# Weights of the first layer by one row gather and a trip through DRAM; the last layers spread over three tiles

## The edit

Three things. w0 becomes a gather of 32 rows (w0r) with 1 added on the diagonal by VectorE, a write to DRAM and four transfers into a w0bd that GpSimd has zeroed; the added diagonal takes the place of the transposes of x that were accumulated under each mix. The loads of wo, w3 and ball are issued before the trip of w2, and the diagonal of w2 moves from GpSimd to VectorE. GpSimd starts the quads sooner, with the gather of bnd behind the first of them. In the loop x2_out stays with tile n - 2, the adapters and the output go to tile n - 3, keys(n + 1) are transposed after the products with v, and o_mixed has a bank of its own. The counts of filler matmuls change from 14, 20 and 8 to 36, 18 and 6.

```diff
-        O_BANK, Y_BANK, X_BANK = 4, 6, 7
+        O_BANK, OM_BANK, Y_BANK, X_BANK = 4, 5, 6, 7
 ...
-        names = ("ints consts fdata wqkv wo w3 ball msd msp i0 it tw dg qi bi bndg kvs w2g w2i w2s w2dl w2bd w2dd "
+        names = ("ints consts fdata wqkv wo w3 ball msd msp it tw dg qi bi bndg kvs w0g w0i w0s w0l w2g w2i w2s w2dl w2bd w2dd "
 ...
-                 "qtp qte ktp kte sp smn ex pt ob on omp ome x2p x2d yap yae yp ye dch").split()
+                 "w3i qtp qte ktp kte sp smn ex pt ob on omp ome x2p x2d yap yae yp ye dch").split()
 ...
-        w0_sem = [sem(f"w0_{i}") for i in range(NT)]
 ...
                 sp.dma_start(xs[:, half_of(half), :], x_rows[:, half_of(half), :]).then_inc(x_sem[half], 16)
+            sp.wait_ge(S["w0i"], 1)
+            sp.dma_start(w0_b, w0r[:, :]).then_inc(S["w0s"], 16)
+            sp.wait_ge(S["msp"], 1)
+            sp.wait_ge(S["w0s"], 16)
+            w0_of = w0_b.rearrange("(i b) (c d) -> b c i d", b=BPT, c=T)
+            for b in range(BPT):
+                rows = slice(32 * b, 32 * b + 32)
+                sp.dma_start(w0bd[rows, :, rows], w0_of[b]).then_inc(S["w0l"], 16)
+            sp.dma_start(wo_sb[:, :, :], wo).then_inc(S["wo"], 16)
+            sp.dma_start(w3_sb[:, :, :], w3).then_inc(S["w3"], 16)
+            sp.dma_start(ball_sb[:, :], ball).then_inc(S["ball"], 16)
             sp.wait_ge(S["w2i"], 1)
 ...
-            def load_w0(i):
-                gather(w0bd[:, i, :], w0, i0[:, i:i + 1], w0_sem[i])
-
 ...
 
+            nc.gpsimd.memset(w0bd[:, :, :], 0.0).then_inc(S["msp"], 1)
             nc.gpsimd.memset(w2dd[:, :, :], 0.0).then_inc(S["msp"], 1)
+            pool.wait_ge(S["ints"], 16)
+            gather(w0r[:, :], w0, I("subjb")[0:B], S["w0g"])
             pool.wait_ge(S["it"], 1)
             gather(tw[:, :], table12, it[:, 0:1], S["tw"])
-            pool.wait_ge(S["i0"], 1)
-            for i in range(NT):
-                load_w0(i)
             gather(w2r[:, :], w2, I("condb")[0:B], S["w2g"])
+            pool.wait_ge(S["qi"], 1)
+            load_quads(0)
             pool.wait_ge(S["bi"], 1)
             gather(bnd[:, :], kv, bidx[:, 0:1], S["bndg"])
-            pool.wait_ge(S["qi"], 1)
-            load_quads(0)
-            pool.wait_ge(S["w2g"], 16)
-            nc.gpsimd.tensor_scalar(over(w2r[:, :], 0, (T + 1, T)), over(w2r[:, :], 0, (T + 1, T)), 1.0, None, ALU.add)\
-                .then_inc(S["w2i"], 1)
             for i in range(1, NT):
 ...
                     x2a_out(i - 1)
-                if i == 4:
-                    root(2)
             x2a_out(NT - 1)
-            act.wait_ge(S["msp"], 1)
+            root(2)
+            act.wait_ge(S["msp"], 2)
             for k in range(BPT):
 ...
                 act.wait_ge(S["omp"], m + 1)
-                acopy(om[:, :, :, :, :].rearrange("p k b h t -> p (k b h t)"), ps[Y_BANK][:, OM_AT:OM_AT + 256])\
+                acopy(om[:, :, :, :, :].rearrange("p k b h t -> p (k b h t)"), ps[OM_BANK][:, OM_AT:OM_AT + 256])\
                     .then_inc(S["ome"], 1)
 ...
             kt_out(0)
-            for n in range(NT + 2):
-                m = n - 2
+            for n in range(NT + 4):
+                if n >= 4:
+                    y_evacuated(n - 4)
                 for h in range(H):
 ...
                         exponential(n, h)
-                    if h == 0 and m >= 0:
-                        om_evacuated(m)
+                    if h == 1 and 0 <= n - 2 < NT:
+                        om_evacuated(n - 2)
                 if n + 1 < NT:
                     kt_out(n + 1)
-                if m >= 0:
-                    y_evacuated(m)
 
 ...
+            dve.wait_ge(S["w0g"], 16)
+            v.tensor_scalar(over(w0r[:, :], 0, (T + 1, T)), over(w0r[:, :], 0, (T + 1, T)), 1.0, None, ALU.add)\
+                .then_inc(S["w0i"], 1)
 ...
+
+            dve.wait_ge(S["w2g"], 16)
+            v.tensor_scalar(over(w2r[:, :], 0, (T + 1, T)), over(w2r[:, :], 0, (T + 1, T)), 1.0, None, ALU.add)\
+                .then_inc(S["w2i"], 1)
 ...
 
-            for n in range(NT + 2):
-                m = n - 2
+            for n in range(NT + 3):
                 if n < NT:
                     minima(n)
+                if 0 <= n - 3:
+                    adapters_masked(n - 3)
                 if n == 0:
 ...
                     transposes(n, 0)
-                if m >= 0:
-                    x2_added(m)
-                if n < NT:
                     transposes(n, 1)
-                if m >= 0:
-                    adapters_masked(m)
                 if n == 0:
 ...
                     masks(slice(2, NT))
-                    v.tensor_scalar(m3[:, :], I("adapt"), C("aid"), fd[:, 64:65], ALU.is_equal, ALU.mult)
                 if n == 1:
                     rope(3, (4, 5))
-                    dve.wait_ge(S["w3"], 16)
-                    for c in range(2):
-                        ins = v.tensor_tensor(w3_sb[:, c, c * P:(c + 1) * P], w3_sb[:, c, c * P:(c + 1) * P], ident,
-                                              ALU.add)
-                    link(ins)
                 if 1 <= n <= NT:
 ...
                                       ps[X_BANK - c][:, 0:512]).then_inc(S["qte"], 2)
+                    v.tensor_scalar(m3[:, :], I("adapt"), C("aid"), fd[:, 64:65], ALU.is_equal, ALU.mult)
+                    dve.wait_ge(S["w3"], 16)
+                    for c in range(2):
+                        v.tensor_tensor(w3_sb[:, c, c * P:(c + 1) * P], w3_sb[:, c, c * P:(c + 1) * P], ident, ALU.add)\
+                            .then_inc(S["w3i"], 1)
+                if 0 <= n - 2 < NT:
+                    x2_added(n - 2)
 
 ...
 
-            def x_transpose(i):
-                if i % HT == 0:
-                    pe.wait_ge(x_sem[i // HT], 16)
+            def mix(i):
                 if i >= 2:
 ...
                 for c in range(2):
-                    mm(ps[2 * (i % 2) + c][:, 0:P], xs[:, i, c * P:(c + 1) * P], ident, is_transpose=True, start=True,
-                       stop=False)
-
-            def mix(i):
-                pe.wait_ge(w0_sem[i], 16)
-                for c in range(2):
-                    last = mm(ps[2 * (i % 2) + c][:, 0:P], xs[:, i, c * P:(c + 1) * P], w0bd[:, i, :], start=False,
+                    last = mm(ps[2 * (i % 2) + c][:, 0:P], xs[:, i, c * P:(c + 1) * P], w0bd[:, i, :], start=True,
                               stop=True)
 ...
             pe.wait_ge(S["msd"], 1)
-            keep_busy(5, 14)
+            keep_busy(5, 36)
             pe.wait_ge(S["consts"], 16)
-            for i in range(2):
-                x_transpose(i)
+            pe.wait_ge(S["w0l"], 64)
+            for half in range(2):
+                pe.wait_ge(x_sem[half], 16)
             mix(0)
 ...
                     pe.wait_ge(S["w2dd"], BPT)
-                    pe.wait_ge(S["qte"], NT)
-                else:
-                    pe.wait_ge(S["ye"], m)
                 for k in range(2):
-                    last = mm(ps[Y_BANK][:, OM_AT + P * k:OM_AT + P * k + P], o_sb[:, m % 2, k, :],
+                    last = mm(ps[OM_BANK][:, OM_AT + P * k:OM_AT + P * k + P], o_sb[:, m % 2, k, :],
                               w2dd[:, 2 * m + k, :], start=True, stop=True)
 ...
+                    pe.wait_ge(S["qte"], NT)
 ...
                 pe.wait_ge(S["x2d"], m + 1)
+                if m == 0:
+                    pe.wait_ge(S["w3i"], 2)
                 for c in range(2):
 ...
-            for n in range(NT + 2):
-                m = n - 2
+            for n in range(NT + 3):
 ...
-                if m >= 0:
-                    o_mixed(m)
+                if n == NT + 1:
+                    adapters(n - 3)
+                    y_out(n - 3)
+                if 0 <= n - 2 < NT:
+                    o_mixed(n - 2)
+                if 0 <= n - 3 and n != NT + 1:
+                    adapters(n - 3)
+                    y_out(n - 3)
+                if n == 0:
+                    keep_busy(Y_BANK, 18)
 ...
-                    pv(n - 1, 0)
-                    pv(n - 1, 1)
-                if n + 1 < NT:
-                    keys(n + 1)
-                if n < 2:
-                    keep_busy(Y_BANK, 20 if n == 0 else 8)
-                if m >= 0:
-                    x2_out(m)
-                if 1 <= n <= NT:
-                    pv(n - 1, 2)
-                if m >= 0:
-                    adapters(m)
-                    y_out(m)
-                if 1 <= n <= NT:
-                    pv(n - 1, 3)
+                    for g in range(G):
+                        pv(n - 1, g)
 ...
+                    keep_busy(Y_BANK, 6)
 ...
-                if m >= 0:
-                    y_done(m)
+                if n + 1 < NT:
+                    keys(n + 1)
+                if 0 <= n - 2 < NT:
+                    x2_out(n - 2)
+                if 0 <= n - 3:
+                    y_done(n - 3)
 ...
-    def blocks(w):
-        full = np.zeros((w.shape[0], BPT, HD, BPT, HD), np.float32)
```

(25 more changed lines are left out.)

## The program it belongs to

```python
# L0, L2: a 32x32 matrix for each sequence, picked by an index
def _L0_cond_ref(x, subjects, weights):
    ...
    w = weights[subjects]
    out = jnp.einsum('bct,bcd->bdt', x, w)
# L1: q, k, v projections, rms norm and rope, k and v put into a paged cache,
# attention over a window of 128, 8 heads on 4 groups of keys, projection Wo
def _L1_cond_ref(x, Wq, Wk, Wv, Wo, q_norm_scale, k_norm_scale, k_blocks, v_blocks, block_tables, kv_lens):
    ...
# L3: x W^T plus an adapter of rank 16 for each sequence
x = x + _L0_cond_ref(x, itok_B_0_7, L0_cond_weights)
x = x + _L1_cond_ref(x, L1_cond_Wq, ..., itok_Bx257_0_4111, itok_B_37_3939)
x = x + _L2_cond_ref(x, itok_B_1_198, L2_cond_weights)
x = x + _L3_cond_ref(x, L3_cond_W, L3_cond_A, L3_cond_Bm, L3_cond_scalings, itok_B_0_6)
```

## Baseline

| | |
|---|---|
| time, median of 3 | 144.25 us (143.28 to 147.66) |
| the profiled execution | 142.74 us, its span 140.8 us |
| mean granted TensorE clock | 0.952 |
| TensorE matmul busy | 119.3 us (85%) |
| VectorE (DVE) busy | 87.2 us (62%) |
| ScalarE (ACT) busy | 61.6 us (44%) |
| GpSimd (POOL) busy | 63.4 us (45%) |
| w2r gather, issue to landing | 2.8 us |

### Profiler output for the unedited kernel

How to read it: one execution, slowest core, us unless ns; L and a number is a source line. 1 busy time by engine, 2 the same in 40 slices (tenths; PEclk the granted TensorE clock), 3 DMA queues, 4 the chain that set the end, 5 groups by cost and what they waited for, 6 DMA issues and landing times.

```text
span 140.8 us, 5862 instructions
## 1 busy us (share of the span) xinstructions
PE 119.3 (85%) x2550; PEld 102.5 (73%) x2550; DVE 87.2 (62%) x322; ACT 61.6 (44%) x160; POOL 63.4 (45%) x65
## 2 busy tenths in 40 slices
PE   6949999996049992599888999999999999989872
PEld 7838988875049891399776978879688787959651
DVE  3699999999800930993899747566374764821220
ACT  3063735475167767810711916337191552711111
POOL 5477778750005877787787787772000000000000
PEclk9999999999757999658999999999999999999999
DMA  4931238999992010211021122121010101001011
GB/s 129 368 95 58 59 88 264 254 326 346 334 288 73 12 50 20 51 22 43 15 56 19 45 53 61 48 59 43 5 42 5 44 5 42 5 0 42 5 37 37
DMA packets 10121, 12.49 MB, mean 89 GB/s; under 512 B 4440, under 2 KB 7906, under 8 KB 10096
## 3 DMA queue, kind: packets, MB, share of 16 engines
q0 software_dynamic: 3456, 6.74, 16.9%
q1 hardware_dynamic: 6352, 4.82, 11.5%
q10 hardware_dynamic: 288, 0.56, 1.2%
HBM read 13.38 MB, written 2.38 MB: 112 GB/s over the span
## 4 chain that ended last, share of the span: by engine, by line
PE 58%; DMA 11%; POOL 9%; DVE 7%; ACT 5%; issue 4%; SPq 4%; POOLq 0%; ACTq 0%
PE pp L848 14%; PE pp L724 7%; PE pp L832 7%; PE pp L874 6%; DMA w2d<-w_b 6%; POOL w0bd L253 6%; PE pp L890 5%; SPq L230 4%; PE pp L862 4%; PE pp L882 4%; PE pp L788 4%; PE pp L896 3%; DVE sm L623 3%; DMA ii<-ints 2%; DMA w_b<-w2r 2%
## 5 line engine op out<-in xcount | busy, mean ns | idle before, releaser
L253 POOL DMA_INDIRECT kvw<-kv_tok,oidx x40 | 41.2, 1031 | 24.4 <-issue 24.4
L389 ACT ACTIVATE pr<-sm,mn 128x160 f32<-128x160 f32 x64 | 21.9, 417 | 18.8 <-DVE mn L623 18.8
L848 PEld LDWEIGHTS pp<-kvw,PT 32*64 32x64 f32 x1280 | 20.8, 132 | 4.4 <-issue 2.6
L623 DVE CUSTOM_DVE_ANT_0 sm<-pp,mask 128x160 f32<-128x160 f32 x64 | 16.3, 320 | 12.0 <-PE pp L832 12.0
L848 PE MATMUL pp<-kvw,PT 32*64 32x33 f32 x1280 | 23.4, 220 | 0.0
L724 PE MATMUL pp<-ones 128*128 128x128 f32 x116 | 18.5, 333 | 1.1 <-DVE ones L426 1.1
L724 PEld LDWEIGHTS pp<-ones 128*128 128x128 f32 x116 | 17.8, 246 | 1.2 <-DVE ones L426 1.1
L718 PE MATMUL pp<-wqkv_sb,x0T 128*128 128x128 f32 (+1 forms) x96 | 16.7, 317 | 0.3
L290 ACT ACTIVATE sq<-pp 128x256 f32<-128x256 f32 x8 | 3.1, 384 | 29.1 <-PE pp L896 29.1
L718 PEld LDWEIGHTS pp<-wqkv_sb,x0T 128*128 128x128 f32 x96 | 14.0, 190 | 2.2 <-ACT q L290 0.5
L633 DVE STREAM_TRANSPOSE PT<-pr 128x640 f32<-128x640 f32 x16 | 13.2, 836 | 2.5 <-ACT pr L389 2.5
(11 more groups left out here) (162 smaller groups left out, 177.4 us busy)
## 6 DMA issues: line engine op xcount, KB each, us to landing
kv_tok<-kvn SPq DMA_DIRECT2D x2, 520.0 KB, 7.1
xs<-x SPq DMA_DIRECT2D x2, 512.0 KB, 5.8
out<-sq SPq DMA_DIRECT2D x8, 128.0 KB, 1.8
kvw<-kv_tok,oidx POOLq DMA_INDIRECT x40, 2.6
wqkv_sb<-wqkv ACTq DMA_DIRECT2D x1, 512.0 KB, 3.8
w_sb<-w SPq DMA_DIRECT2D x1, 384.0 KB, 6.6
cst<-consts SPq DMA_DIRECT2D x1, 286.5 KB, 4.2
w2d<-w_b SPq DMA_DIRECT2D x8, 32.0 KB, 7.7
```

Of the source, the lines that this page charges most:

```text
L253: pool.indirect_dma_start(out=dst, out_offset=None, in_=src, in_offset=bass.IndirectOffsetOnAxis(ap=idx, axis=0), **kw).then_inc(s, 16)
L389: nc.scalar.activation(pr[:, h // HPG, :, h % HPG, :], sm[:, h, :].rearrange("p (c s) -> p c s", s=T), ACT.Exp, bias=mn[:, n % 2, h:h + 1] ...
L623: v.tensor_tensor_reduce(out=sm[:, h, :], in0=ps[h // HPG][:, WQ * (h % HPG):WQ * (h % HPG) + WQ], in1=mask[:, n, :], scale=1.0, scalar=FA ...
L848: last = mm(ps[O_BANK + b % 2][half:half + 64, E_ * g:E_ * g + E_], PT[rows, n % 2, g, c, :], kvw[rows, n, c, at:at + E_], start=(c == 0), ...
```

## Measured

New time over old: 1.0219, so slower.

The changed kernel is slower: 147.37 us median (146.02 to 151.67) against 145.78 us (143.28 to 147.66) in the same series; the ratio is 1.0219, with a 95% interval of 1.0137 to 1.0301: slower beyond the noise, while the interval leaves open whether by more or by less than 2%. The profile taken with this result is of an execution of 151.01 us, so what follows is read, where nothing else is said, from a second profile of the same kernel, an execution of 147.23 us with a span of 145.3 us. Against the profile of before (span 140.8 us) 4.5 us are to be explained; the ratio stands for about 3.

A forecast was written before the change was run, and what follows sets the result against it. The prediction took a full TensorE in the loop and the chain of waits ahead of it as bounds. Terms +3.6, +0.9, -1.5 and -0.4 summed to +2.6, raised to +3.5 for contention: 147.8 us, range 144 to 152.

The forecast's parts named there:

- That an iteration takes 8.4 us and keeps its matmuls, so that nothing is won in it: Main loop: TensorE is full at about 8.4 us an iteration and its matmuls stay, so no gain there.
- The first mix at 18 to 19 us: Ahead of the projections: mixing waits for all of w0, by 8 + 3.5 + 3 + 4 us, instead of starting at 8.9.
- The terms of w0's trip through DRAM: Ahead of the first mix: after the diagonal at 8 us, 3.5 + 3 + 4 us, estimated from w2's trip.
- Net +3.6 us ahead of the loop: Ahead of the loop: projections about 8 us later, x0 mixing near 45 instead of 40.6, 0.9 back; +3.6 us.
- The projections end 4.0 us later and not 8: End of the projections: first mix nine to ten us later, less 1.3 for transposes, so about 8 later, at 42.
- strongest other way: w0 lands by 15 us, the 6.7 us gap swallows the delay, fillers run at full clock: 140.5 us; faster given 0.12.
- The 0.9 us to be had back by a full clock under x0's mixing: Start of x0's mixing: it runs without the slow clock, 0.9 us back.
- keys(2), the transposes of the third tile's keys, behind the q transposes, +0.9 us: Second loop iteration: keys(2) move behind the q transposes and expose the KT copy, +0.9 us.
- The tail, -1.5 us: Tail: spreading the last layers hides three of four waits of about 0.5 us, -1.5 us.
- Fewer fillers, -0.4 us: Filler matmuls: fewer of them save about 0.4 us.

## Review

### Why the prediction was right, and where its sum was not

The forecast was 147.8 us (144 to 152), slower as the likeliest case, by a sum of +3.5 us; measured were 147.37 us and 2.2% more than before. That the total holds is luck: its terms ahead of the loop were too dear, a gain in the loop was denied, the largest loss was missing, and these errors cancel.

- **The main cause of the slower time is a fall of TensorE's clock inside the new main loop, which the forecast did not have.** In the third and fourth iteration of the loop the granted clock was 0.50 and 0.74, and they took 21.5 us; before, at 1.00, they took 16.8. That is +4.7 us, where the two profiles differ by 4.5 in all; all else adds up to about nothing. A later iteration of the same profile took 7.69 us at full clock, so the two would have taken some 15.4, and the fall cost about 6 us (an estimate from these rows). In the executions that the ratio compares the granted clock over the whole span was 0.894 to 0.918 in the changed kernel and 0.916 to 0.963 in the one before. With the transposes of keys moved ahead of the fillers and 12 fillers instead of 6 in the second iteration it was 0.939 to 0.963, the low stretch was 7 us instead of 17, the two iterations took 17.7 us, and the kernel was 1.8% faster than the one before (ratio 0.982, 0.965 to 0.999) instead of 2.2% slower. TensorE had idled 3.45 us in three pieces ahead of the fall (the longest 1.49 us). The Trainium skill, "TensorE: Matmul & The Clock Gate", section "A second HAM failure mode: psum-queue depth-cycling", tells of a kernel whose frequent short idling between groups of matmuls made the clock swing between its two levels; the changed kernel's profile agrees with it, with no gap above 1.5 us in the 8 us ahead of the fall.
- **That an iteration takes 8.4 us and keeps its matmuls, so that nothing is won in it: wrong.** At full clock an iteration of the new loop takes 7.6 to 7.7 us, with the same matmuls. By the chain of waits the product with v takes 2.46 us in one piece against 2.72 in three, the adapters' first group 0.45 against 0.64, the last group 0.43 against 0.63: grouping the last layers next to one another saves 0.65 us an iteration. Equal work on a saturated engine was taken for equal time.
- **The first mix at 18 to 19 us: 14.8 us.** The terms of w0's trip through DRAM were taken from the trip of w2, which ran beside the quads and x0's projections (3.3 us to write, 8.2 to land). w0 travels ahead of the quads, and took 1.9 us to write, 1.8 for four issues and 1.9 to land; only its gather took longer than forecast (4.6 us instead of 2.8, with the diagonal added at 9.4 us instead of 8). The Trainium skill, "DMA: Bandwidth & Descriptors", section "Anatomy of one DMA — SWDGE (gpsimd) path", gives a transfer issued by GpSimd about 2.0 us of fixed cost; the 1.9 us from issue to landing here are close to it, though these transfers were issued by SyncE.
- **Net +3.6 us ahead of the loop: +1.0 us** in the profile read here. The projections end 4.0 us later and not 8. As forecast, x0's mixing then followed the projections, 3.3 us behind them, but from 41.15 us instead of 45: the gap of 6.7 us in which TensorE had waited for w2bd swallowed 3.4 of the 4.0 us. This was the forecast's own strongest other way (the pieces of w0 land by 15 us and the gap swallows the delay), and it happened. The 0.9 us to be had back by a full clock under x0's mixing did not come: from its start to the first scores 15.5 us passed against 15.1, and 15.4 in the other profile of the changed kernel, in which the first group of the mixing did run at full clock. In that other profile TensorE idled 4.5 us for w0 instead of 2.7, its clock fell, and the first scores came 3.7 us later than before: there the forecast's net held, by another cause. The route of w0 alone, with the old loop, cost 2.5 us (ratio 1.018, 1.009 to 1.026) at the granted clock of before.
- **keys(2), the transposes of the third tile's keys, behind the q transposes, +0.9 us: right.** TensorE waited 0.81 us for the KT copy there, and with the keys put early and nothing else changed it did not.
- **The tail, -1.5 us: +0.1 us.** From the last scores to the end 23.2 us against 23.0. The waits in it did get fewer: behind the last product with v the chain has three of about 0.4 us. But a pause of 1.05 us stands within that product, which no wait explains and which the profile of before has nowhere; the forecast had no such term. With like pauses in iterations 2 and 5 (1.15 and 0.95 us) they come to 3.15 us of the changed kernel's time, most of what the shorter iterations saved. The chain of waits of the changed kernel:

```profile
133.31 1.05 issue
...
136.03 0.43 DVE sq L645
...
138.56 0.39 ACT om L292
...
140.20 0.43 DVE sq L645
```

- **Fewer fillers, -0.4 us: the first iteration became 2.3 us shorter.** The fillers themselves took 1.0 us less (36 matmuls in 5.91 us against 40 in 6.92), as part of them ran at full clock (granted 0.80 in that iteration against 0.68). The rest is not theirs: a wait of 1.8 us for the minima ahead of them is gone with the new order, and one of 0.8 us for the KT copy behind them came. It was the second half of the other way (the fillers run at full clock), and it happened in part.

What stays open. The route of w0 alone lost almost as much as the whole change, without a low clock in the loop from its second iteration on, so how the 2.2% divide between route and loop is not settled: the parts do not add up. That the idling in the second iteration brings the clock down is likely, not shown. For it: less idling there restored the granted clock, and six fillers more without the keys put the fall off to the fourth iteration. Against it: with the new loop alone the clock fell at 64.7 us, after only 0.81 us of idling since the first scores; taking the fillers out of the old loop did not slow it (ratio 0.998, 0.991 to 1.006); keys early alone left a low stretch (144.56 and 146.58 us beside 142.0); and the repaired loop with the old route of w0 gained nothing (1.010, 0.993 to 1.028). The repair is shown to undo the loss; what decides in each case whether and when the clock falls is not. Whether the pauses within the products with v take part in it was not tried.

### What to carry to other kernels

When a saturated engine's work is reordered, price two things that the sum of its matmuls hides: the joints between groups (0.65 us an iteration were won here) and the idling that the new order leaves ahead of the stretch where the engine must run at full clock (here the two iterations behind it took 4.7 us more). After any reordering of TensorE's program, read the granted clock iteration by iteration, and fit the fillers to the new waits again before judging the order; here that turned 2.2% slower into 1.8% faster. Price a trip through DRAM by a transfer that runs in the same traffic: the same kind of trip took 3.8 us, issues apart, ahead of the quads' gathers and 11.5 us beside them.

### What the runs showed of the hardware

- The clock fell to half after several short idle pieces, none above 1.5 us, summing to 3.45 us in the 8 us before; in the old order without its fillers, 3.05 us of idling at the same place went with a shorter fall (0.76 and 0.90 in the second and third iteration), and full clock from the fourth on. With the new loop and the old route of w0 it fell after a single 0.81 us in 9 us.
- TensorE pauses of 0.6 to 1.7 us for which the profile shows no wait, nearly all of them within the products with v, come two to four times in every profile of the changed loop and once in two of the three profiles of the old loop; the profile of the kernel before has none of that length. They stand at fixed counts of TensorE's instructions, whatever the program does there: by the trace ahead of them lie 724 or 725, 979, 1233, 1486 or 1487, 1741, or 2504 or 2505 matmuls, with as many weight loads (one more in some), so their places are about 254 matmuls (508 instructions) apart or a multiple of that. In six profiles with the new route and the new loop that is the 136th of the 160 matmuls in the second iteration, and without the 8 fillers in the old loop it is within a product with v as well, at 724. A place that goes by the count and not by the code points to the supply of instructions, in blocks; no run here tries it.
